# Two decoder layers on one core: a joint last gate chunk, a split last projection and a new order of transfers

### What does this kernel compute?

```python
for layer in (0, 1):
    xn = LN(x)
    q, k, v = split_heads(xn @ W + b)              # 16 heads of 16; layer 0: Q(W), no b
    s = softmax(mask(q @ k.T / 4)) @ v             # causal, 1024 x 1024 per head
    s = s @ Wo + bo                                # layer 0: Q(Wo), no bo
    if layer == 0:                                 # 704 hidden columns
        h = sigmoid(xn @ Q(w1).T) * (xn @ Q(w2).T)
        g = silu(h @ Q(w3).T)
    else:                                          # 1024 hidden columns
        h = silu(xn @ w_gate) * (xn @ w_up)
        g = silu(keep_2_largest_of_4(h) @ w_down)
    x = x + s * g
```

### What does the change do?

Four things change.

- Layer 0's last chunk (64 real gate and 64 real up columns): the up columns are copied into the free half of the gate chunk's weights, and one product gives gate in partitions 0 to 63 and up in 64 to 127 of one bank. The next user of the bank waits for the product on VectorE instead of ScalarE's read. The unused half of that chunk of `hid` is set to zero once.
- The last two output projections of layer 1: each in two PSUM banks of its own, first the sum over the first half of the channels for all, then the second; bias, multiplication and addition on VectorE, tile by tile.
- Layer 1: the low part of the turned rows ahead of the comparisons in the last chunk of a block; the low parts of the last three weight pieces two chunks later in block 0.
- Order: SyncE issues what runs beside a block (layer 0: the stacks for the attention) ahead of the load of x for a later block; two of layer 0's early max tiles go behind the second half of the last down projection, and their maxima behind the last gate product.

```diff
@@ class TernaryBegin
     def vector_between(self, dve, k, half, m):
         if (k, half, m) == (0, 0, 0):
             self.heads.vector(dve, 2)
+            self.up.ready(dve, 2)
+            self.copy_last().then_inc(self.up.rounded, 2)
...
             self.heads.ready(pe, 3)
+            self.up.ready(pe, 3)
@@ class SplitBegin
             self.weights.vector(dve, i)
+        self.weights.ready(dve, 7)
@@ gate_pass
+    def joint(half, m):
+        return not sparse and half == 1 and m == NCH - 1
...
         for k in range(BLOCKS):
+            beside(sp, k)
             if k + 2 < BLOCKS:
                 load_x(sp, k + 2, x_stored)
-            beside(sp, k)
             store_parts(k, 0)
...
         def chunk_gate(k, half, m):
             n = hidden_no(k, half, m)
-            act.wait_ge(gate_full, n + 1)
+            if joint(half, m):
+                act.wait_ge(up_full, n + 1)
+            else:
+                act.wait_ge(gate_full, n + 1 - (0 if sparse else k))
             after(act, hid_done, n - 1)
             func = ACT.Silu if sparse else ACT.Sigmoid
-            nc.scalar.activation(act_gate[:, n % 2], banks(k, ("h", half, m))[:, 0], func).then_inc(gate_taken, 1)
+            gate, out = banks(k, ("h", half, m))[:, 0], act_gate[:, n % 2]
+            if joint(half, m):
+                gate, out = gate[0:P // 2], out[P // 2:P]
+            nc.scalar.activation(out, gate, func).then_inc(gate_taken, 1)
...
-            nc.vector.tensor_tensor(hid[:, half, m], banks(k, ("h", half, m))[:, 1],
-                                    act_gate[:, n % 2], ALU.mult).then_inc(hid_done, 1)
+            out, full, gate = hid[:, half, m], banks(k, ("h", half, m))[:, 1], act_gate[:, n % 2]
+            if joint(half, m):
+                out, full, gate = out[0:P // 2], banks(k, ("h", half, m))[P // 2:P, 0], gate[P // 2:P]
+            nc.vector.tensor_tensor(out, full, gate, ALU.mult).then_inc(hid_done, 1)
...
         if not sparse:
+            nc.vector.memset(hid[P // 2:P, 1, NCH - 1], 0.0)
             begin.vector(dve, 0)
...
                     split = first_half_ahead(k, half)
+                    if half and m == NCH - 1 and k < BLOCKS - 1:
+                        low_xT(dve, k + 1)
                     if sparse and split:
                         two_of_four(*split, m)
                     if half == 0 and k < BLOCKS - 1 and not (sparse and k == 0 and m < 2):
                         layer_norm(nc, dve, k + 1, m, ln_sems, ln_bufs)
-                    if half and m == NCH - 1 and k < BLOCKS - 1:
-                        low_xT(dve, k + 1)
...
-                if sparse and k == 0 and chunk == ("h", 1, 1):
+                if sparse and k == 0 and chunk == ("h", 1, 3):
                     begin.vector_late(dve)
...
             out_gate(BLOCKS - 1)
+            beside(dve, BLOCKS, 2)
...
-            elif bank == 0:
+            elif bank == 0 and not joint(kind[1], kind[2]):
                 pe.wait_ge(gate_taken, hidden_no(at, kind[1], kind[2]) + 1)
...
         def up(k, half, m):
-            for which, full in ((0, gate_full), (1, up_full)):
+            for which, full in ((0, up_full),) if joint(half, m) else ((0, gate_full), (1, up_full)):
...
             down(BLOCKS - 1, 0)
+            beside(pe, BLOCKS, 1)
             down(BLOCKS - 1, 1)
-            beside(pe, BLOCKS, 1)
+            beside(pe, BLOCKS, 2)
@@
-EARLY = ([... (8, 0)] * 3 + [(8, 1)] * 5,
+EARLY = ([... (8, 0)] * 3 + [(8, 1)] * 3 + [(8, 2)] * 2,
@@ plan_banks
-    for item in BEHIND:
-        give((item, B - 1), [LATE_BANK])
+    for n, item in enumerate(BEHIND):
+        give((item, B - 1), [LATE_BANK - 2 * n, LATE_BANK - 2 * n - 1] if layer else [LATE_BANK])
@@ attention_pass
+    def last_vector(dve):
+        for n, (_, i) in enumerate(BEHIND):
+            dve.wait_ge(ends_loaded[i % 2], ((B - 1) * 2 + i // 2 + 1) * 32)
+            after(dve, gated, (B - 1) * 4 + i - 1)
+            for j in range(2):
+                cols = slice(j * D, (j + 1) * D)
+                scaled, gate_in, new = s_scaled[:, i % 2, cols], flat(pair_of(g_in, i))[:, cols], \
+                    flat(pair_of(x_old, i))[:, cols]
+                at = B * 4 - len(BEHIND) + (n * 2 + j) * 2
+                dve.wait_ge(small_full, len(ORDER) - len(BEHIND) + n * 2 + j + 1)
+                nc.vector.tensor_tensor(scaled, ps[:, plan[("o", i), B - 1][0][j], 0:D], small[:, S_PB:S_PB + D],
+                                        ALU.add).then_inc(s_done, 1)
+                dve.wait_ge(s_done, at + 1)
+                nc.vector.tensor_tensor(gate_in, scaled, gate_in, ALU.mult).then_inc(s_done, 1)
+                dve.wait_ge(s_done, at + 2)
+                ins = nc.vector.tensor_tensor(new, gate_in, new, ALU.add)
+            ins.then_inc(x_added, 1)
...
+    def last_tensor(pe):
+        for c in range(KI):
+            for item in BEHIND:
+                i = item[1]
+                if c == 0:
+                    banks_free(pe, (item, B - 1))
+                pe.wait_ge(attn_ready, ((B - 1) * KI + c) * 2 + i // 2 + 1)
+                for j in range(2):
+                    tile = slice((2 * i + j) * P, (2 * i + j + 1) * P)
+                    for n, (wp, ap) in enumerate(passes):
+                        ins = nc.tensor.matmul(ps[:, plan[item, B - 1][0][j], 0:D], attn[ap][:, c, tile],
+                                               w_out_parts[wp][:, c], start=(c == 0 and n == 0),
+                                               stop=(c == KI - 1 and n == len(passes) - 1), skip_group_check=True)
+                    if c == KI - 1:
+                        ins.then_inc(small_full, 1)
@@ build
+        rest, first_up = HID[0] % P, up
+        def copy_last():
+            return nc.vector.tensor_copy(first_up[:, 0, :, 5, rest:P], first_up[:, 1, :, 5, 0:rest])
...
             heads_1.gpsimd(pool, no_work)
-            heads_1.late_gpsimd(pool)
...
-            heads_1.late_vector(dve)
+            heads_1.last_vector(dve)
...
-            heads_1.late_tensor(pe)
+            heads_1.last_tensor(pe)
```

More of the change, by code:

```diff
@@ L80 @@
 Heads = namedtuple("Heads", "sync gpsimd scalar vector tensor early_sync early_gpsimd early_scalar early_vector "
-                            "early_tensor late_gpsimd late_scalar late_vector late_tensor out_stored exp_done pv_done s_done")
+                            "early_tensor late_gpsimd late_scalar late_vector late_tensor last_vector last_tensor "
+                            "out_stored exp_done pv_done s_done")
 def no_work(*_):
@@ L230, with __init__ @@
     DOWN_AT, OUT_AT = (0, 1, 2), (1, 0, 0)
-    def __init__(self, up, heads, down):
-        self.up, self.heads, self.down = up, heads, down
+    def __init__(self, up, heads, down, copy_last):
+        self.up, self.heads, self.down, self.copy_last = up, heads, down, copy_last
     def load(self, sp):
@@ L978 @@
 BEHIND = [("o", 2), ("o", 3)]
-EARLY = ([(k, n) for k in range(3, 7) for n in range(5)] + [(7, 0), (7, 1), (7, 2), (7, 3), (7, 7), (7, 8)] + [(8, 0)] * 3 + [(8, 1)] * 5,
+EARLY = ([(k, n) for k in range(3, 7) for n in range(5)] + [(7, 0), (7, 1), (7, 2), (7, 3), (7, 7), (7, 8)] + [(8, 0)] * 3 + [(8, 1)] * 3 + [(8, 2)] * 2,
          [(7, n) for n in range(5, 10)] + [(8, 0)] * 3 + [(8, 1)] * 20 + [(8, 3)] * 3 + [(8, 4)] * 3)
@@ L1622, in attention_pass @@
     return Heads(sync, gpsimd, scalar, vector, tensor, early_sync, early_gpsimd, early_scalar, early_vector, early_tensor,
-                 late_gpsimd, late_scalar, late_vector, late_tensor, out_stored, exp_done, pv_done, s_done)
+                 late_gpsimd, late_scalar, late_vector, late_tensor, last_vector, last_tensor, out_stored, exp_done,
+                 pv_done, s_done)
 Kept = namedtuple("Kept", "consts small gammas minus_half bn mv var_eps rstd causal ident_b max_in max_tmp max_parts maxT "
@@ L1681, in build @@
         f0d.raw = place("down_raw", [P, f0d.columns], F32)[:]
+        rest, first_up = HID[0] % P, up
+        def copy_last():
+            return nc.vector.tensor_copy(first_up[:, 0, :, 5, rest:P], first_up[:, 1, :, 5, 0:rest])
         f0w.total, a0w.total, f0d.total = kept.ps[:, 6], kept.ps[:, 7], kept.ps[:, 6, P:2 * P]
-        gate_0 = gate_pass(nc, place, 0, x, g_dram[0], stack_dram[0], v_dram[0], TernaryBegin(f0w, a0w, f0d), [up], [down], [w],
+        gate_0 = gate_pass(nc, place, 0, x, g_dram[0], stack_dram[0], v_dram[0], TernaryBegin(f0w, a0w, f0d, copy_last), [up], [down], [w],
                            kept, gammas[:, 4:5])
```

### What does the profiler show before the change?

How to read it: one execution, slowest core, us unless ns; L and a number is a source line. 1 busy time by engine, 2 the same in 40 slices (tenths; PEclk the granted TensorE clock), 3 DMA queues, 4 the chain that set the end, 5 groups by cost and what they waited for, 6 DMA issues and landing times.

```text
span 1556.9 us, 52126 instructions
## 1 busy us (share of the span) xinstructions
PE 1460.5 (94%) x22428; PEld 942.3 (61%) x22428; DVE 1257.2 (81%) x1927; ACT 936.0 (60%) x1358; POOL 480.7 (31%) x647
## 2 busy tenths in 40 slices
PE   5989998999999998978999999997999999999996
PEld 4868785445455454446888888885545545545543
DVE  7766757998998887847888888888898898898871
ACT  5545565776776776774444454431677676676684
POOL 2544442335334344352000000000233434434434
PEclk9999999999999999999999999996999999999998
DMA  3467821524615416014122122149441442532301
GB/s 136 140 148 171 216 81 60 129 58 109 131 46 132 108 49 183 17 49 138 35 83 81 50 82 83 44 87 160 88 112 46 137 104 58 143 84 65 106 4 56
DMA packets 119974, 148.22 MB, mean 95 GB/s; under 512 B 10720, under 2 KB 92768, under 8 KB 119392
## 3 DMA queue, kind: packets, MB, share of 16 engines
q1 hardware_dynamic: 119744, 144.88, 36.2%
HBM read 93.19 MB, written 50.86 MB: 93 GB/s over the span
## 4 chain that ended last, share of the span: by engine, by line
PE 77%; DVE 14%; issue 3%; ACT 2%; POOL 2%; DMA 1%; SPq 1%; POOLq 0%; DVEq 0%; ACTq 0%
PE ps L1533 15%; PE ps L1576 15%; PE ps L1598 14%; PE ps L832 11%; PE ps L868 8%; DVE max_in L1422 6%; PE ps L843 4%; PE ps L1508 3%; PE ps L854 2%; PE ps L1538 2%; ACT a_probs L1394 1%; PE ps L1498 1%; DVE f_hT L491 1%; DVE f_hid L675 1%; DVE f_beats L711 1%
## 5 line engine op out<-in xcount | busy, mean ns | idle before, releaser
L1422 DVE TENSOR_REDUCE max_in<-ps 128x2 f32<-128x1024 f32 (+3 forms) x768 | 700.7, 948 | 107.1 <-PE ps L1533 76.6
L1394 ACT ACTIVATE a_probs<-ps 128x1024 f32<-128x1024 f32 (+3 forms) x768 | 596.9, 809 | 252.4 <-PE ps L1576 249.6
L1533 PE MATMUL ps<-a_stack 96*32 96x512 bf16 (+5 forms) x5736 | 412.1, 329 | 32.5 <-DVE max_in L1422 20.5
L1576 PE MATMUL ps<-a_stack 99*32 99x512 bf16 (+3 forms) x6144 | 388.1, 328 | 7.9 <-DVE f_g_out L734 3.9
L1598 PE MATMUL ps<-a_probs,a_v 128*17 128x512 f32 (+3 forms) x3072 | 319.3, 487 | 6.1 <-POOL a_probs L1326 3.1
L1533 PEld LDWEIGHTS ps<-a_stack 96*32 96x32 bf16 (+1 forms) x5736 | 164.4, 96 | 240.0 <-DVE max_in L1422 92.1
L832 PE MATMUL ps<-f_xT,f_up 128*128 128x512 f32 x1152 | 288.2, 401 | 15.2 <-DVE f_xT L654 7.3
L1326 POOL TENSOR_SCALAR_AFFINE_SELECT a_probs<-a_probs 128x512 f32<-128x512 f32 x256 | 164.5, 643 | 366.5 <-ACT a_probs L1394 366.4
L832 PEld LDWEIGHTS ps<-f_xT,f_up 128*128 128x128 f32 x1152 | 215.3, 191 | 70.2 <-DVE f_hid L675 13.7
L1576 PEld LDWEIGHTS ps<-a_stack 99*32 99x32 bf16 x6144 | 123.6, 96 | 122.3 <-issue 34.7
L1538 PE MATMUL ps<-causal,ident_b 128*32 128x32 bf16 (+2 forms) x3820 | 187.3, 186 | 0.0
(11 more groups left out here) (111 smaller groups left out, 1320.2 us busy)
## 6 DMA issues: line engine op xcount, KB each, us to landing
a_stack<-qk_parts SPq DMA_DIRECT2D x384, 128.0 KB
qk_parts<-f_parts SPq DMA_DIRECT2D x32, 768.0 KB, 6.0
values<-f_v_out SPq DMA_DIRECT2D x16, 544.0 KB, 4.3
a_v<-values SPq DMA_DIRECT2D x64, 136.0 KB, 2.5
gate<-f_g_out SPq DMA_DIRECT2D x16, 512.0 KB, 3.0
a_g_in<-gate SPq DMA_DIRECT2D x32, 256.0 KB, 3.8
f_x_in<-in_x SPq DMA_DIRECT2D x8, 512.0 KB, 4.6
a_x_old<-in_x SPq DMA_DIRECT2D x16, 256.0 KB, 2.8
```

What stands on the lines that cost most here:

```text
L1394: nc.scalar.activation(probs[:, at:at + 2, 0:w], pair_at(("E", no), w), ACT.Exp).then_inc(exp_done, 1)
L1422: nc.vector.tensor_reduce(max_in[:, gn % 2, piece, 2 * p:2 * p + 2, i], pair_at(("M", no), w), AX.X, ALU.max).then_inc(max_taken, 1)
L1533: ins = nc.tensor.matmul(out[c:c + strip], q_stack[g][0:PRODUCTS, head, i * P + c:i * P + c + strip], keys, start=True, stop=True)
L1576: ins = nc.tensor.matmul(out[c:c + VW], k_stack[g][0:PRODUCTS + MAXROWS, head, j * P + c:j * P + c + VW], q_stack[g][0:PRODUCTS + MAXROWS, ...
```

### What were the times without the change?

| | |
|---|---|
| time, median of 3 (lowest to highest) | 1554.82 us (1553.77 to 1563.8) |
| the profiled execution's own time | 1558.64 us |
| its span | 1556.9 us |
| TensorE busy | 1460.5 us, 94% |
| VectorE busy | 1257.2 us, 81% |
| ScalarE busy | 936.0 us, 60% |
| GpSimd busy | 480.7 us, 31% |
| mean granted TensorE clock | 0.979 |
| chain that ended last | PE 77%, DVE 14%, issue 3%, the rest below 3% each |
| TensorE in layer 0's gate stage, 25 to 235 us, by stretches of 35 us | 32.9, 32.1, 31.5, 34.2, 32.4, 34.0 us |
| TensorE in layer 1's gate stage, 750 to 990 us, by stretches of 40 us | 39.2 to 39.3 us each |
| TensorE's matmuls of hidden chunks (L832) | 1152 |

### What happened to the run time?

Run time went down by 1.3%.

The kernel after took 1539.31 us (median of 4, 1534.97 to 1540.43), the kernel before 1557.79 us (median of 4 runs beside it, 1553.77 to 1563.8). The ratio is 0.9873, with a 95% interval from 0.9831 to 0.9915: 1.3% faster, or 19.8 us.

The account below looks back on a forecast made before the run. TensorE was taken to bound both gate stages, with single stalls for VectorE or a DMA. Terms of 6 + 4.5 + 3 + 3 + 4.5 = 21 us, taken as 20 off 1554.82, gave 1535 us, between 1526 and 1545 us.

Parts of the forecast that it names:

- the joint chunk: Layer 0's gate stage: four of eight TensorE instructions dropped a block, about 0.92 us each over seven blocks; about 6 us.
- the order of transfers: Layer 0: first stacks' queries and keys issued ahead of the x load; 3.33 us wait and slow spell go; 4.5 us.
- the end of layer 0's gate stage: VectorE finishes the gate ahead of two maxima; of TensorE's 3.9 us wait for it some 3 us go.
- the start of layer 1's: Layer 1's gate stage: TensorE's 4.4 us wait for turned rows shrinks, weight halves return as work next block; 3 us.
- the end: Last projections: first half fits in TensorE's idleness; last store waits until about 5.7 us after the start, before 10.2; 4.5 us.
- way to the other side: TensorE waits for VectorE's product; postponed weight halves stall layer 1's second block; end near 1558 us; within 1% had 0.28.

### Why was the prediction right in its total, and where it was wrong?

The forecast was 1535 us, 20 us less than before, in a range from 1526 to 1545 us; 1539.31 us was measured, 19.8 us less by the ratio. It was a sum of five terms: 6 us for the joint chunk, 4.5 us for the order of transfers, 3 us at the end of layer 0's gate stage, 3 us at the start of layer 1's, 4.5 us at the end. The first failed, the second was too small, the third and fourth were too large by the stretches, and 6.1 us of the 18.2 us between the two profiled spans lie in layer 0's attention, for which there was no term. That the gain still came out near the 20 us forecast is luck.

**Main cause: the order of transfers.** Layer 0's stacks for the attention (queries and keys that come back from DRAM) used to be issued behind the load of x, which waits for the normalised rows of a block. With the stacks first as the only change to the kernel before, it took 1545.96 us against 1559.22 us, 13.1 us less (ratio 0.9916, 0.9892 to 0.9940), between half and two thirds of the whole gain (9.5 us by the stretches that the order can touch, 13.1 us by the time). The stretch between the fourth and fifth turns (TensorE's transposes of the normalised rows, one a block) fell from 35.27 to 26.99 us. What the order is worth depends on what it is added to: with the old order put back into the changed kernel TensorE waited 5.18 us for a stack, the stretch grew from 28.84 to 33.60 us, and the kernel took 1543.97 us, only about 4.5 us more. In the changed kernel that stretch is 1.9 us longer than with the order alone (26.99 us) or with the joint chunk taken out of the changed kernel (26.96 us).

The forecast had the mechanism and gave it 4.5 us; as a change by itself it was mis-sized. It counted the one wait of 3.33 us and a short slow spell (its own rows give 3.33 us and some 1.75 us, 5.1 us rather than 4.5), but TensorE was idle for 6.3 us between 85 and 120 us (28.74 us busy) and for 1.3 us there with the new order alone (33.66 us busy), its granted clock was 0.89 and 0.91 in the two parts of that window, where it is 1.00 with the new order, and a later stretch also shrank, from 28.09 to 26.94 us.

On the slow spell, "TensorE: Matmul & The Clock Gate" of the Trainium skill (Part 1: What's actually happening) gives the array's clock two levels, idle 1.2 GHz and busy 2.4 GHz. The traces agree: after the 3.33 us wait eight matmuls take 3.66 us, and 2.08 us at the same place with the new order, where TensorE did not wait; 0.89 and 0.91 are means of stretches with both levels.

**The step that failed: the joint chunk.** The forecast was that the four matmuls saved a block, 0.92 us, shorten seven blocks, 6 us in all, because the chain that follows (ScalarE, VectorE, the next chunk) starts at the end of TensorE's work and moves with it. With layer 0's last chunk computed again as two full products, gate and up, and nothing else undone, the kernel took 1538.96 us (ratio 0.9876), the same as with the joint one (0.9873). The chain starts elsewhere: ScalarE reads the gate half, and it starts 0.97 us after the values' matmuls end whether an up half follows or not. From there the high part, two sigmoids and two products of the gate output, the hidden product and the maximum run one after the other, and TensorE's next max tile waits for the last. "Perfetto Trace Analysis" of the Trainium skill (Per-engine timelines, the part on TensorE) says that VectorE's and ScalarE's queues are strict FIFOs. The chain agrees: in the kernel after the change the sigmoid of the next chunk starts at 175.28 us, behind the gate output's two, which take 1.07 us from 174.33 us.

From the end of the values to the second hidden chunk it was 6.85 us with the full chunk and 6.98 us with the joint one. With the gate output moved out of that chain the joint chunk does pay: 5.56 us against 6.46 us there, and 1536.90 us against 1543.18 us for the kernel, though only 3.7 us of the 5.6 us between these two profiled spans lie in the blocks up to the eighth turn. The four matmuls were worth 0.94 us of TensorE's time a block, as forecast; that this time shortens the block is what failed.

The forecast's way to the other side, TensorE waiting for VectorE's product and the postponed weight halves stalling layer 1's second block, was real and small: TensorE's waits for the hidden product grew from 7.2 to 11.7 us, 1.0 us of it in layer 0's second block and 3.5 us in layer 1's stretch from second to third turn.

**The end of layer 0's gate stage: right in the wait, less in the stretch.** Two early max tiles were moved behind the last down projection, and 3 us were forecast. The wait for the gate output fell from 3.9 to 1.4 us; with the order of transfers alone it stayed at 3.9 us. This part was not undone by itself. With the full chunk in the changed kernel the stretch from the eighth turn to the first score tile fell from 47.94 to 45.01 us. With the joint chunk it is 47.46 us: TensorE waited 1.60 us for a maximum and ran at a mean clock of 0.83 from 220 to 240 us. The four other kernels with the joint chunk took 44.5 to 46.1 us for the stretch, with a mean clock of 0.91 to 0.95 in the same 20 us.

**The start of layer 1: right in kind, too large.** 3 us were forecast; layer 1's second to third turn fell by 1.9 us, and with only this part undone 1.7 us of it was gone again. TensorE's wait for the turned rows shrank from 4.4 to 0.5 us, and its waits for the hidden product in that stretch grew from 0.7 to 4.2 us. What was left is mostly the clock: twelve matmuls behind the 4.4 us wait took 4.60 us, and 3.04 us behind the 0.5 us wait. The reordered rows and the postponed weight halves were undone together, so which of them brought the new waits is not shown.

**The end: right.** 4.5 us were forecast; from the start of the last projection to the end it is 8.8 us in place of 13.1 us, and 13.2 us with the old end put back. The last addition ends 5.9 us after that start, where the forecast had 5.7 us.

**What no term had:** layer 0's attention, where nothing was changed, took 472.30 us against 478.44 us. 1.5 us of it lie in its first group, which TensorE began at half clock before and at full clock after; that is not tied to the length of the wait ahead of it, since with a wait of 1.4 us this group took 26.2 to 28.7 us in seven profiles, and 27.2 us in the other one with 3.9 us. 3.2 us lie in one group of 24 slots, with idleness that the profile puts down to nothing ("issue"). That group took 33.1 us in the one profile of before and 28.9 to 31.0 us in the eight other profiles, the one with the old order of transfers in the changed kernel among them (28.9 us). So the order doesn't explain it; whether it is chance in that profile stays open. It may also be why the order alone gave 13.1 us in time and 9.5 us in the stretches it can touch.

### What carries over to other kernels?

Before counting saved matmuls as time, find where the other engines' chain starts: if it starts at a half that you do not shorten, the saving becomes waiting, and what stands in the chain (here the output of an earlier block) has to go first. A queue issued in program order is part of the schedule: a transfer that waits for a late event holds back those behind it, which could have gone half a block sooner. Work put off in a stage whose second engine is nearly full (VectorE was busy for 41.0 of 44 us here) comes back as other waits: against 3.9 us less of one wait stood 3.5 us more of others, and the stretch became 1.7 us shorter, mostly through the clock.

### What did the runs show of the hardware?

Between 40 and 60 us TensorE has the same wait in every profile of a kind. It is 3.01 us with the joint chunk, and behind it the granted clock fell in four profiles of five; it is 1.97 or 1.98 us with the full chunk, and the clock fell in one of four. Elsewhere it fell behind 3.33 us (eight matmuls took 3.66 us, not 2.08 us), and behind 1.60 us with a further 0.41 us close after it (24 matmuls took 4.87 us, not 3.03 us). So the length of one wait does not say by itself whether the clock falls, and a single profile can be several us off: the changed kernel's four times span 5.5 us, and the profile of the kernel with the full chunk came from its fastest run. In all nine profiles TensorE idles once in the same group of layer 0's attention, for 0.5 to 3.4 us, with nothing that the profile shows releasing it; that group's length follows it, from 29.0 us (idle 0.5) and 28.9 us (0.9) over 30.6 us (2.6) to 33.1 us (3.4). What it is, no run here shows.
